# FFN, attention, FFN on one core: the first seam in one block, and another order of work in the attention groups

### Which function is being tuned?

```python
x = x + 0.5 * ffn(layernorm(x), router_w, router_bias, Wu, Wg, Wd, Su, Sg, Sd)
x = x + attn(layernorm(x), wq_sem, wk_sem, wq_geo, wk_geo, wv, wo, gate_logit)
x = x + 0.5 * ffn(layernorm(x), router_w, router_bias, Wu, Wg, Wd, Su, Sg, Sd)

# attn: 16 heads, 64 semantic and 64 rotary ("geo") features a head, values of 128
qs, ksem = x @ wq_sem, x @ wk_sem
qg, kg = rope(x @ wq_geo), rope(x @ wk_geo)
g = sigmoid(gate_logit)
scores = g * (qs . ksem) / 8 + (1 - g) * (qg . kg) / 8      # then the causal mask
out = softmax(scores) @ (x @ wv)                             # then out @ wo
# ffn: top 2 of 16 experts by logits + bias, silu(x Wu) * (x Wg) @ Wd, plus a shared expert
```

### Which lines change?

The programs of the first FFN pass and of the attention are no longer put into blocks of their own: each engine runs the one and then the other in a single block. At the seam, ScalarE, VectorE, GpSimd and SyncE do their splits, remainders and moves of group 0 in another order and partly on another engine, and two score projections use other banks. In the groups, `BESIDE` and the tables of parts are new, and at three steps each VectorE (`ROWS_FIRST`) and ScalarE (`HIGHS_FIRST`) do the work beside a step behind its transposes instead of around them.

Not shown below: every `@block.engine` of the two phases becomes `@stage.engine` (a `Program`, which only keeps the five functions), each phase returns its `stage`, the mask's two semaphores become one, and the second FFN pass has its block in `build`.

```diff
@@ -339,15 +361,18 @@
         act.wait_ge(self.rope_steps[r], 3 * (which + 1))
         act.activation(turned[:, 2 * which + 1, :].bitcast(F32R), turned[:, 2 * which, :], ACT.Copy).then_inc(self.geo_hi, 1)
 
+    def geo_low_signal(self, r, which):
+        return (self.geo_low_beside, r + 1) if r == which else (self.geo_los[r], 1)
+
     def geo_low(self, engine, r, which):
         turned, _, _ = self.buffers(r)
         engine.wait_ge(self.geo_hi, 2 * r + which + 1)
         engine.tensor_tensor(turned[:, 2 * which, :], turned[:, 2 * which, :], turned[:, 2 * which + 1, :], ALU.subtract)\
-              .then_inc(self.geo_los[r], 1)
+              .then_inc(self.geo_low_signal(r, which)[0], 1)
 
     def geo_move(self, sp, r, which):
         turned, _, _ = self.buffers(r)
-        sp.wait_ge(self.geo_los[r], which + 1)
+        sp.wait_ge(*self.geo_low_signal(r, which))
         move_blocks(sp, self.qk, turned, 0, r, which, self.geo_moved[r])
...
@@ -584,9 +609,10 @@
                 sp.wait_ge(stored, 16 * NT)
             if start is not None:
                 start.next_loads(sp)
-                start.geo_move(sp, 0, 0)
-
-        @block.gpsimd
+                for which in range(2):
+                    start.geo_move(sp, 0, which)
...
@@ -623,10 +649,10 @@
             if start is not None:
                 pool.wait_ge(x_updated, NT)
                 start.rope(pool, 0)
-                for which in range(2):
-                    start.geo_low(pool, 0, which)
-
-        @block.scalar
+                start.geo_low(pool, 0, 1)
+                start.geo_low(pool, 1, 0)
+
+        @stage.scalar
         def _(act):
             def silu_unit(n):
...
@@ -710,15 +736,10 @@
                 act.activation(start.warm[:], start.s_sem[:, 0:1], ACT.Exp)
                 for b in range(KD, 2 * KD):
                     start.norm.high(act, b)
+                start.geo_high(act, 0, 0)
                 start.sem_high(act, 1, 0, chunk_bank(("S", 1, 0)))
-                start.geo_high(act, 0, 0)
-                for which in range(2):
-                    start.geo_out(act, 1, which, chunk_bank(("X", 1, which)))
-                start.geo_high(act, 0, 1)
-                for is_k in range(2):
-                    start.sem_high(act, is_k, 1, chunk_bank(("S", is_k, 1)))
-
-        @block.vector
+
+        @stage.vector
         def _(dve):
             dve.memset(ends[:, 0:1], 0.0)
...
@@ -902,10 +923,10 @@
                 start.sem_low(dve, 0, 0, chunk_bank(("S", 0, 0)))
                 for b in range(KD, 2 * KD):
                     start.norm.low(dve, b)
+                start.geo_low(dve, 0, 0)
                 start.sem_low(dve, 1, 0, chunk_bank(("S", 1, 0)))
-                start.rope(dve, 1)
-
-        @block.tensor
...
@@ -1092,9 +1113,11 @@
                 pe.wait_ge(start.norm.xlo_ready, 2 * KD)
                 for task in PRO_CHUNKS[6:8]:
                     start.project(pe, task, chunk_bank(task))
-                pe.wait_ge(start.x_read, 2)
                 for task in PRO_CHUNKS[8:10]:
+                    pe.wait_ge(start.m_read, PRO_READS.index(("S", task[1], 0)) + 1)
                     start.project(pe, task, chunk_bank(task))
+
+        return stage
 
...
@@ -1114,38 +1137,41 @@
 
 
 BESIDE = {
-    (0, 0): ([], []),
-    (0, 1): ([("X", 0, 0), ("PV", -1)], [("X", 0, 1)]),
-    (0, 2): ([("V", 0), ("W", -1, 0)], []),
-    (0, 3): ([("V", 1), ("W", -1, 1)], []),
-    (0, 4): ([("V", 2), ("G", 0)], [("V", 3)]),
-    (0, 5): ([("S", 0, 0)], [("PV", 0)]),
-    (0, 6): ([("X", 1, 0)], []),
-    (0, 7): ([("X", 1, 1), ("W", 0, 0)], [("W", 0, 1), ("S", 0, 1)]),
-    (1, 0): ([], []),
-    (1, 1): ([("PV", 1)], []),
-    (1, 2): ([], [("W", 1, 0)]),
-    (1, 3): ([("S", 1, 0)], []),
-    (1, 4): ([("S", 1, 1)], [("G", 1)]),
-    (1, 5): ([("W", 1, 1)], [("PV", 2)]),
-    (1, 6): ([], []),
-    (1, 7): ([("W", 2, 0)], [("W", 2, 1)]),
+    (0, 0): ([('X', 0, 0)], []),
+    (0, 1): ([('PV', -1), ('X', 0, 1)], []),
+    (0, 2): ([('V', 0)], [('W', -1, 0)]),
+    (0, 3): ([], [('V', 1), ('W', -1, 1)]),
+    (0, 4): ([('G', 0), ('V', 2)], []),
+    (0, 5): ([('V', 3), ('S', 0, 0)], [('PV', 0), ('X', 1, 0)]),
+    (0, 6): ([], []),
+    (0, 7): ([('X', 1, 1), ('W', 0, 0)], [('W', 0, 1)]),
+    (1, 0): ([('S', 0, 1)], []),
+    (1, 1): ([('PV', 1)], []),
+    (1, 2): ([], [('W', 1, 0)]),
+    (1, 3): ([('S', 1, 0)], []),
+    (1, 4): ([('S', 1, 1)], [('G', 1)]),
+    (1, 5): ([('W', 1, 1)], []),
+    (1, 6): ([('PV', 2)], [('W', 2, 0)]),
+    (1, 7): ([], [('W', 2, 1)]),
 }
 
 STEPS = [(hh, i) for hh in range(2) for i in range(NT)]
-SCORES_AT = dict(zip(STEPS, [1, 0, 0, 0, 0, 0, 0, 0,  0, 0, 2, 0, 1, 0, 1, 0]))
-LOWS_AT = dict(zip(STEPS, [0, 0, 0, 0, 0, 0, 0, 0,  1, 0, 0, 0, 0, 0, 1, 0]))
-EXPS_AT = dict(zip(STEPS, [3, 1, 1, 3, 2, 2, 2, 2,  1, 3, 3, 2, 3, 2, 0, 3]))
-INVERSE_AT = dict(zip(STEPS, [3, 1, 3, 3, 2, 2, 3, 2,  1, 2, 3, 2, 3, 2, 1, 2]))
-
-O_SPLIT, W_SPLIT = (0, 3), (1, 4)
+SCORES_AT = dict(zip(STEPS, [0, 0, 0, 1, 0, 1, 0, 0, 0, 0, 2, 1, 1, 0, 1, 0]))
+LOWS_AT = dict(zip(STEPS, [0, 0, 0, 0, 0, 1, 0, 0, 1, 0, 0, 0, 0, 0, 0, 3]))
+EXPS_AT = dict(zip(STEPS, [1, 1, 2, 3, 2, 2, 3, 3, 2, 2, 3, 2, 2, 3, 2, 3]))
+INVERSE_AT = dict(zip(STEPS, [3, 2, 3, 3, 3, 2, 3, 2, 2, 3, 3, 3, 3, 2, 3, 3]))
+
+ROWS_FIRST = ((1, 4), (0, 6), (0, 3))
+HIGHS_FIRST = ((1, 2), (1, 7), (0, 3))
+O_SPLIT, W_SPLIT, V_SPLIT = (0, 3), (1, 4), (1, 6)
 
 PRO_CHUNKS = [("X", 0, 0), ("X", 0, 1), ("S", 0, 0), ("S", 1, 0), ("V", 0), ("V", 1),
               ("X", 1, 0), ("X", 1, 1), ("S", 0, 1), ("S", 1, 1)]
-PRO_READS = [("S", 0, 0), ("S", 1, 0), ("S", 0, 1), ("S", 1, 1), ("V", 0), ("V", 1)]
-PRO_RING = [("S", 0, 0), ("S", 1, 0)]
+PRO_READS = [("S", 0, 0), ("S", 1, 0), ("V", 0), ("V", 1), ("S", 0, 1), ("S", 1, 1)]
+PRO_VALUES = [("V", 0), ("V", 1)]
+PRO_RING = [("S", 0, 1), ("S", 1, 1)]
 PRO_BANKS = {("X", 0, 0): 2, ("X", 0, 1): 3, ("S", 0, 0): 6, ("S", 1, 0): 7, ("V", 0): 4, ("V", 1): 5,
-             ("X", 1, 0): 0, ("X", 1, 1): 1, ("S", 0, 1): 2, ("S", 1, 1): 3}
+             ("X", 1, 0): 0, ("X", 1, 1): 1, ("S", 0, 1): 6, ("S", 1, 1): 7}
 
 
...
@@ -1156,7 +1182,7 @@
 
 def absent(task, first, last):
 
-    return (first and (task[0] in ("PV", "W") and task[1] == -1 or task in PRO_READS[-2:])) or \
+    return (first and (task[0] in ("PV", "W") and task[1] == -1 or task in PRO_VALUES)) or \
         (last and task[0] in ("X", "S", "G"))
 
...
@@ -1354,8 +1380,8 @@
                     sp.wait_ge(geo_lo, 2 * (2 * (g - 1) + half) + which + 1)
                     move_blocks(sp, qk, rot, par, half, which, geo_moved[half])
 
-            for r, which in ((0, 1), (1, 0), (1, 1)):
-                start.geo_move(sp, r, which)
+            for which in range(2):
+                start.geo_move(sp, 1, which)
 
             def group(g, par, last):
...
@@ -1390,14 +1416,12 @@
                     pool.tensor_tensor(rot[:, 2 * which, :], rot[:, 2 * which, :], rot[:, 2 * which + 1, :],
                                        ALU.subtract).then_inc(geo_lo, 1)
 
-            for which in range(2):
-                start.geo_low(pool, 1, which)
-            pool.sem_clear(ffn_sems)
+            split(wqk_hi, wqk_lo, 2, wqk[:, LO, :], raw_qk[:], wqk[:, HI, :])
+            pool.wait_ge(exp_done, 1)
             for part in (LO, HI):
                 for G in range(2):
                     at = pt_col(G, QT * G + 3, 2)
                     pool.memset(pt[:, part, at:at + P].bitcast(F32), 0.0).then_inc(pt_zero, 1)
-            split(wqk_hi, wqk_lo, 2, wqk[:, LO, :], raw_qk[:], wqk[:, HI, :])
 
             def group(g, par, first, last):
                 if not last:
@@ -1411,11 +1435,12 @@
                     split(wv_hi, wv_lo, g + 2, wv[:, LO, :], raw_vo[:], wv[:, HI, :])
 
             group(0, 0, True, False)
+            pool.sem_clear(ffn_sems)
             for g in range(1, GROUPS - 1):
                 group(g, g % 2, False, False)
             group(GROUPS - 1, 1, False, True)
 
-        @block.scalar
+        @stage.scalar
         def _(act):
             def exps(tile):
...
@@ -1490,13 +1515,18 @@
                     act.wait_ge(m_ready, after)
                 act.activation(hi, raw, ACT.Copy).then_inc(done, 1)
 
-            for which in range(2):
-                start.geo_high(act, 1, which)
             for c in range(2):
                 act.wait_ge(m_ready, PRO_CHUNKS.index(("V", c)) + 1)
                 act.activation(v[:, HI, 2 * c:2 * c + 2, :].rearrange("p t n -> p (t n)"), start.places["V", c], ACT.Copy)\
                    .then_inc(m_hi, 1)
+            start.geo_out(act, 1, 0, start.places["X", 1, 0])
+            start.geo_high(act, 0, 1)
+            start.geo_out(act, 1, 1, start.places["X", 1, 1])
+            for is_k in range(2):
+                start.sem_high(act, is_k, 1, start.places["S", is_k, 1])
+            start.geo_high(act, 1, 0)
```

(107 more changed lines are left out.)

### What did one profiled run look like?

How to read it: one execution, slowest core, us unless ns; L and a number is a source line. 1 busy time by engine, 2 the same in 40 slices (tenths; PEclk the granted TensorE clock), 3 DMA queues, 4 the chain that set the end, 5 groups by cost and what they waited for, 6 DMA issues and landing times. The chain is left out here.

```text
span 726.6 us, 11775 instructions
## 1 busy us (share of the span) xinstructions
PE 657.1 (90%) x3868; PEld 562.0 (77%) x3868; DVE 480.9 (66%) x1289; ACT 395.0 (54%) x884; POOL 290.7 (40%) x259
## 2 busy tenths in 40 slices
PE   8899977599899999999989999999998997989990
PEld 5678855488798889879879888987987987677870
DVE  6734469666857757767785775776778777854444
ACT  4345424575756747656575674765657554344430
POOL 1265356464354324326435433432643000066325
PEclk9789999799999999999999999999999999999995
DMA  8946541521403213032030321303113000956634
GB/s 296 345 126 148 117 149 48 123 65 32 103 1 73 50 53 72 1 102 56 19 102 2 73 53 49 74 1 102 43 32 73 1 1 28 318 189 175 128 95 144
DMA packets 36747, 66.50 MB, mean 92 GB/s; under 512 B 5904, under 2 KB 17040, under 8 KB 36560
## 3 DMA queue, kind: packets, MB, share of 16 engines
q1 hardware_dynamic: 32176, 53.42, 25.1%
q0 software_dynamic: 4512, 12.33, 7.7%
HBM read 37.68 MB, written 11.27 MB: 67 GB/s over the span
## 5 line engine op out<-in xcount | busy, mean ns | idle before, releaser
L1429 ACT ACTIVATE at_probs<-at_S,at_low 128x128 f32<-128x128 f32 (+7 forms) x128 | 95.3, 745 | 45.6 <-DVE at_low L1557 45.4
L1568 DVE TENSOR_TENSOR at_pt<-at_TR,at_pt 128x512 fp32r<-128x512 f32 (+1 forms) x192 | 100.5, 551 | 23.0 <-ACT at_pt L1438 20.7
L1557 DVE CUSTOM_DVE_ANT_0 at_S<-at_S,st_mask 128x128 f32<-128x128 f32 (+7 forms) x128 | 96.3, 752 | 6.1 <-PE at_S L1668 5.9
L1438 ACT ACTIVATE at_pt<-at_TR 128x512 fp32r<-128x512 f32 (+1 forms) x192 | 87.0, 490 | 22.8 <-PE at_TR L1699 22.2
L1699 PE MATMUL at_TR<-all_consts,at_probs 128*128 128x128 f32 x576 | 84.5, 274 | 13.5 <-DVE at_pt L1568 12.3
L603 POOL DMA_INDIRECT f_rows<-xn_dram,f_sources x62 | 59.6, 962 | 74.0 <-DVE f_sources L818 44.1
L1699 PEld LDWEIGHTS at_TR<-all_consts,at_probs 128*128 128x128 f32 x576 | 66.6, 140 | 23.1 <-issue 17.0
L212 POOL TENSOR_TENSOR st_rot<-st_rot,st_cs 128x512 f32<-128x512 f32 x15 | 19.4, 1290 | 156.1 <-ACT st_x L1452 151.7
L1666 PE MATMUL at_S<-all_qk 128*128 128x512 f32 (+1 forms) x192 | 72.9, 379 | 8.6 <-DVE at_v L1615 8.4
L1390 POOL TENSOR_TENSOR st_rot<-st_rot 128x512 f32<-128x512 f32 x28 | 35.6, 1292 | 80.2 <-ACT st_rot L1471 80.2
L1667 PE MATMUL at_S<-all_qk 128*128 128x512 f32 (+1 forms) x192 | 67.3, 350 | 0.0
(11 more groups left out here) (223 smaller groups left out, 1733.0 us busy)
## 6 DMA issues: line engine op xcount, KB each, us to landing
all_qk<-st_rot SPq DMA_DIRECT2D x120, 128.0 KB, 2.4
un_w_routed<-in_w_ffn SPq DMA_DIRECT2D x16, 768.0 KB, 11.5
y_dram<-f_rows SPq DMA_DIRECT2D x30, 256.0 KB, 2.5
st_raw_qk<-in_w_qk SPq DMA_DIRECT2D x9, 512.0 KB, 3.6
st_raw_vo<-in_w_v SPq DMA_DIRECT2D x8, 256.0 KB, 2.9
st_raw_vo<-in_w_o SPq DMA_DIRECT2D x8, 256.0 KB, 2.9
f_w_raw<-in_w_ffn SPq DMA_DIRECT2D x4, 384.0 KB, 4.1
xn_dram<-f_rows SPq DMA_DIRECT2D x3, 512.0 KB, 8.0
```

The costliest lines, as they stand in the source:

```text
L1429: act.activation(probs_of(i, n), scores_of(i, n), ACT.Exp, bias=low[:, i % 4:i % 4 + 1], scale=-1.0, accum_out=total[:, i % 4:i % 4 + 1]). ...
L1438: act.activation(pt_cells(HI, i // QT, kt0, n, i % QT), TR[:, (BATCH[i] + c) % 2, 0:n, :], ACT.Copy)\
L1557: dve.tensor_tensor_reduce(scores_of(i, n), scores_of(i, n), mask[:, N - n:N], 1.0, 3.0e38, ALU.add, ALU.min, low[:, i % 4:i % 4 + 1]).the ...
L1568: dve.tensor_tensor(pt_cells(LO, i // QT, kt0, n, i % QT), TR[:, (BATCH[i] + c) % 2, 0:n, :], pt_cells(HI, i // QT, kt0, n, i % QT).bitcas ...
```

### What were the times without the change?

| | |
|---|---|
| median of 3 runs | 727.13 us (727.12 to 728.06) |
| the profiled execution, its own time | 728.31 us |
| its span in the trace | 726.6 us |
| TensorE matmul busy | 657.1 us, 90% |
| VectorE busy | 480.9 us, 66% |
| ScalarE busy | 395.0 us, 54% |
| GpSimd busy | 290.7 us, 40% |
| transposes waiting for the transposed low part, 170 to 590 us | 12.1 us in 13 waits |

### Faster or slower?

Change in run time: -1.7%.

The changed kernel takes 715.48 us (median of 5 runs, 713.44 to 717.32) against 727.12 us (median of 5, 725.66 to 728.06). The ratio is 0.983, with a 95% interval of 0.9811 to 0.985: 1.5 to 1.9% faster. The profiled execution took 713.98 us, with a span of 712.3. The sums of busy time hardly moved (TensorE 657.1 to 655.5 us, VectorE 480.9 to 481.9), so what went is idle time.

A forecast was written before the change was run, and what follows sets the result against it. In the groups TensorE was taken as the bound, 49.7 us busy of 52. From 727.1 us, 6 for the seam and 2 for the groups were subtracted, giving 719.1 us, range 714.5 to 723.5.

The forecast's parts named there:

- The seam brings 6 us less: Between FFN block and attention: without the barrier and with rotary half 0 first, scores start about 5.7 us sooner; seam 6 us less.
- VectorE's late remainders of the second half: At the seam: VectorE's second-half remainders, some 3.5 us, come after its first row minimum, partly hidden behind projections; 0.5 us charged.
- A shorter idle keeps the clock up: Behind the seam's gap, where the clock stood at 0.50 for 4.3 us: shorter idle may keep or restore it sooner; 0.5 gained.
- The groups bring a third of 12.1 us: Attention groups: a third of TensorE's 12.1 us waiting for transposed remainders goes, minus new waits of scores and banks; 2 us less.
- The projections' adds put behind a row: Attention groups: adds placed behind the rows address exactly the 12.1 us in which TensorE waits for transposed remainders.
- The way to slower, 733 us: Later adds holding banks or totals cost each of 8 groups 1 us, VectorE's seam returns 4 of 6; slower 0.09.

### Why was the prediction right, and where its terms were not?

**The main cause** of the 1.7% is the order within the attention groups, above all at their end: the exponentials and the inverse of the next group's first row, and the minimum of its second, no longer stand ahead of the transposed copies (ScalarE) and their low parts (the remainders, VectorE) that TensorE waits for. In the kernel before, at each group's end, ScalarE's copy stood behind 0.37 us of exponentials for which it had waited 1.02 us, and TensorE's next transposes waited 1.08 us for the remainder behind that copy. Which of the three orders carries how much was not separated. With the new tables of the groups alone, and the old seam with its barrier, the kernel took 716.53 us, ratio 0.9834, against 0.983 for the whole change. With only five entries changed for the last two steps of a group the kernel before took 720.47 us, ratio 0.9885, two thirds of the gain; with the same steps turned back in the changed kernel it took 721.58 us, ratio 0.9901.

- **Time and direction.** Predicted 719.1 us, 714.5 to 723.5, with 0.87 for faster; measured 715.48, ratio 0.983 (0.9811 to 0.985). Range and direction held, the range in part by luck: of the 8 us forecast, 6 were put on the seam and 2 on the groups, while the runs put 3.1 on the seam alone and 12 on the groups alone. Too much for the one made up for part of what was missing in the other, and the time came out 3.6 us under the point.
- **The seam brings 6 us less.** About twice too much. Its first half was right: the prediction said that the move lands near 134 us and scores start about 5.7 us sooner; they started at 133.3 us, 5.3 us sooner against the last projection of the FFN part (a gap of 3.5 us instead of 8.8). But it took the lead at the first scores for the lead at the end. The new seam alone was worth 3.1 us (interval 1.5 to 4.7), and in the traces the eight transposes of group 0's first head start 1.8 us earlier in the mean.
- **At the seam, VectorE's late remainders of the second half cost 0.5 us.** Too small. TensorE waited 2.47 us for the remainder of the second half, since its accumulator bank was the next projection's. The later wait for the values' remainder, 1.6 us instead of 0.8, is the new order's: the kernel with the old seam and the new order has it too. The remainders took longer as well: the rotary one on VectorE took 1.47 us, while a rotary step of the same shape takes 0.69.
- **A shorter idle keeps the clock up: 0.5 gained.** Wrong in sign for the profiled run. The granted clock fell in the 3.1 us gap all the same and came back at 143.6 us, after 10 us at half (0.52 and 0.50), with the second wait of 2.47 us in between; before it was 4.3 us at half. TensorE: Matmul & The Clock Gate in the Trainium skill, section "What's actually happening", names two states of this clock, 1.2 and 2.4 GHz, set by how busy the engine has been recently. The rows agree: 512-column matmuls start 0.43 us apart at 0.50 and 0.23 us apart at 1.00, and the lower level follows the waits.
- **The groups bring a third of 12.1 us, minus new waits: 2 us.** This term had the largest error. The mechanism was named rightly, as the transposes' wait for the transposed remainder, and mis-sized: the new order alone was worth 12 us. All 12.1 us of these waits went from the groups, and only about 2 us of waits for exponentials came: the period fell from 60.55 to 58.65 us, over seven periods 13 us. I had discounted the row without looking at which instruction stood ahead of the remainder in those waits; the timeline of one group end shows it.
- **The projections' adds put behind a row address exactly these 12.1 us.** They don't. With VectorE's work put ahead of the row again at step (1, 4), the kernel took 715.8 us, ratio 0.9833, though 4.9 us of these waits came back. The values product's later step is worth about 0.5 us a group: with it moved back the kernel took 718.35 us, ratio 0.9875. The part that counts, 1.25 us a group when done alone, is the tables' last two steps, which the prediction didn't single out.
- **The way to slower, 733 us, by waits for accumulator banks in the groups and a seam that gives back 4 of its 6 us.** The time did not come, as TensorE's waits in the groups show none for a bank. But its second half did: at the seam VectorE's late remainders, with the clock, left 1.8 us of the 5.3 us by which the scores started sooner.

What stays open: how the seam's 3 us add to the order's 12, since the two together brought 12.4. The whole change (0.983) and the order alone (0.9834, 0.9792 to 0.9876) can't be told apart by their times; only the traces show the changed kernel 2.0 us ahead at the end of group 0's first head, 1.0 of it already there ahead of the seam. And why the FFN part ends 129.0 to 133.1 us into the span in runs of the same code isn't settled.

### What carries over to other kernels?

In a software pipeline in which each engine takes its work in program order, as in these timelines, look at what stands directly ahead of the instruction that ends the bottleneck's wait, in the engine that makes it and in the one before that: work for a later row, however short (0.37 us of exponentials), brings its own wait with it when it stands first. Removing the barrier here moved the first instruction by 5.3 us and the end by about 3, so follow the lead to a landmark some 30 us later before it is counted. And a row of waits is neither a price nor a bound: one wait of 0.68 us a group came back without any cost, another of 0.7 us a group cost 0.9, and taking away one of 1.08 us brought 1.25.

### What did the runs show of the hardware?

VectorE's subtraction of two float32 tiles in SBUF, 128x512, took 1.47 us from 135.22 us on in the changed kernel, while GpSimd was at its own 2.37 us subtraction (133.77 to 136.14); the rotary steps of the same shape took 0.69 us from 130.06 on, with GpSimd idle. In the run with the new seam alone VectorE started 0.18 us behind GpSimd, and took 2.75 us (timeline of that run):

```profile
136.72 2.37 POOL L1408 TENSOR_TENSOR st_wqk<-st_raw_qk,st_wqk 128x1024 fp32r<-128x1024 f32 x1
...
136.90 2.75 DVE L370 TENSOR_TENSOR un_geo_buffers<-un_geo_buffers 128x512 f32<-128x512 f32 x1 [0.36 <-ACT un_geo_buffers L362]
```

GPSIMD Engine Reference in the Trainium skill, section "1. Specifications", says that GpSimd shares its SBUF interfaces with VectorE and that instructions with two SBUF inputs contend. The durations agree. In all five traces with the new seam this VectorE subtraction ended 0.55 us behind the end of GpSimd's, whether it had started early or late (it took 1.47, 1.57, 2.03, 2.72 and 2.75 us). So the two didn't share the time: VectorE's did its work when GpSimd's was done. A remainder handed from GpSimd (1.29 us) to VectorE, as the new seam does, isn't done in 0.69 us while GpSimd works beside it, and the difference, 0.78 us in the changed kernel and 2.06 with the new seam alone, is part of TensorE's waits of 2.47 and 2.73 us for the remainder that comes next (an estimate: VectorE has no pause between the two).

The granted clock didn't fall at the same moment behind equal gaps. In the changed kernel the first scores, behind a wait of 3.10 us, ran at half speed (0.43 us for 256 columns). In the run that turns the last two steps of a group back, the same instruction behind the same wait ran at full speed, and the fall came 1.2 us later, at matmuls of 384 columns (its timeline):

```profile
133.82 0.36 PE L1703 MATMUL at_S<-all_qk 128*128 128x256 f32 x1 [3.12 <-DMA all_qk<-st_rot]
...
134.61 0.34 PE L1703 MATMUL at_S<-all_qk 128*128 128x384 f32 x1
...
134.99 0.52 PE L1705 MATMUL at_S<-all_qk 128*128 128x384 f32 x1
```

So one trace doesn't fix how long TensorE works at half speed behind such a gap.
